# Six look-up steps in four heads, the last table turned between pieces of the last layer, and three leaves in eight of the last two tables on ScalarE

## What was changed

The pace of the look-ups beside the heads goes from five to six steps in four heads, and to two in each slot after the heads (it was three). In the last two of the eight tables leaves 3, 5 and 7 go to ScalarE, the rest stay on GpSimd. On VectorE the low parts of the last layer's first eight pieces are taken one a slot from the 30th slot on, and no longer after all slots; the low parts of the other pieces stand behind more of the second layer norm. On TensorE the last table's two halves, which were turned before the second tile's output projection, are turned between the first pieces of the last layer (ScalarE's copies alike), and the small turn for the norm test stands earlier. Further, the first query chunk's sums lie in a bank of their own, so the first key chunk does not wait for its copy; in each third slot of a group, ScalarE copies projected queries or keys ahead of the next exponentials.

```diff
--- before.py
+++ after.py
@@ -90,8 +90,8 @@
 DQ_FIRST = 3
 DQ_BEFORE = DQ_FIRST * DQ_OPS - 3
 LOOKS_BEFORE_LOW = 5
-DQ_FOUR_SLOTS = 5
-DQ_SLOT_LATE = 3
+DQ_FOUR_SLOTS = 6
+DQ_SLOT_LATE = 2
 DQ_AHEAD = 2
 LEAVES = SPAN // 2
 WIDE_BITS = 8
@@ -157,6 +157,8 @@
 
 def leaf_engine(o, j):
 
+    if o >= OTILES - 2:
+        return BY_SCALAR if j in (3, 5, 7) else BY_POOL
     if (o, j) >= (DQ_FIRST - 1, LEAVES // 2):
         return BY_POOL
     return (BY_SCALAR, BY_POOL)[j % 2]
@@ -172,7 +174,7 @@
     late = [(o, j) for o in range(DQ_FIRST - 1, OTILES) for j in range(LEAVES)
             if (o, j) >= (DQ_FIRST - 1, LEAVES // 2) and leaf_engine(o, j) == BY_SCALAR]
     return [(o, j) for o, j in late
-            if 1 + next((i for i in range(HEADS) if dq_until(i - 1) >= leaf_after(o, j)), HEADS) - 1 == s]
+            if next(i for i in range(SLOTS) if dq_until(i - 1) >= leaf_after(o, j)) + j // 2 == s]
 
 
 def by_vector(n):
@@ -402,6 +404,8 @@
         def proj_bank(m):
             return k_ps[:, 0:QN] if m == Q else k_ps[:, :]
 
+        first_q = q_ps[:, 0:QN]
+
         def projected(g, m):
 
             return qk[:, g % 2, 0:QN] if m == Q else qk[:, g % 2, QN:QN + SEQ]
@@ -640,7 +644,7 @@
 
                     for t in range(OWN):
                         act.wait_ge(scores_done[t], (g - 1) * GH)
-                act.activation(projected(g, m), proj_bank(m), ACT.Identity, bias=bias[:, m, g:g + 1],
+                act.activation(projected(g, m), proj_bank(m) if g or m else first_q, ACT.Identity, bias=bias[:, m, g:g + 1],
                                scale=SCALE if m == K else 1.0).then_inc(qk_kept, 1)
 
             def leaf(o, j):
@@ -725,10 +729,14 @@
 
             exponentials(0)
             for s in range(SLOTS):
+                if s % GH == 2:
+                    for g, m in qk_parts_of_slot(s):
+                        keep_projected(g, m)
                 if s % GH != GH - 1 and s < HEADS:
                     exponentials(s + 1)
-                for g, m in qk_parts_of_slot(s):
-                    keep_projected(g, m)
+                if s % GH == 0:
+                    for g, m in qk_parts_of_slot(s):
+                        keep_projected(g, m)
                 for number, kind, index in fills_of_slot.get(s, []):
                     if kind == "group":
                         spread_inverse(index)
@@ -750,9 +758,6 @@
                     leaf(o, j)
                 if HEADS - 4 <= s < HEADS + 4:
                     split_piece(F_CHUNK + s - HEADS + 4)
-            for s in (SLOTS, SLOTS + 1):
-                for use in fills_of_slot[s]:
-                    weights_turned(*use)
             def x1_hi(t):
                 for half in range(2):
                     bank = banks[TURN_BANKS[2 * t + half]]
@@ -764,13 +769,16 @@
                 act.activation(squares[t], x1n[t], ACT.Square, accum_out=norm_sq[:, t:t + 1])\
                     .then_inc(squares_done, 1)
 
-            for n in range(F_CHUNK + KT, F_CHUNK + KT + 4):
-                split_piece(n)
             x1_hi(0)
             square(0)
-            for n in range(F_CHUNK + KT + 4, F_CHUNK + KT + 6):
+            for s in (SLOTS, SLOTS + 1):
+                for use in fills_of_slot[s]:
+                    weights_turned(*use)
+            for n in range(F_CHUNK + KT, F_CHUNK + KT + 2):
                 split_piece(n)
             x1_hi(1)
+            for n in range(F_CHUNK + KT + 2, F_CHUNK + KT + 6):
+                split_piece(n)
             square(1)
             for n in range(F_CHUNK + KT + 6, F_CHUNK + PIECES):
                 split_piece(n)
@@ -984,6 +992,8 @@
                             .then_inc(tr_free, 1)
                 if s < HEADS:
                     look_up(min(dq_until(s - 1) + 1, dq_until(s)))
+                if HEADS - 3 <= s < HEADS + 5:
+                    split_lo(dve, F_CHUNK + s - HEADS + 3)
                 if s % GH >= 2 and s + GH < HEADS:
                     maximum(s // GH + 1, s % GH - 2)
                 if s % GH == GH - 1 and s < HEADS:
@@ -1016,21 +1026,15 @@
                     dve.tensor_tensor(x1T_lo[cols], banks[TURN_BANKS[2 * t + half]].rearrange("p (k t) -> p k t", k=4),
                                       x1T_hi[cols].bitcast(F32), ALU.subtract).then_inc(x_lo_done, 1)
 
-            for n in range(F_CHUNK, F_CHUNK + KT):
-                split_lo(dve, n)
             x1_statistics(0)
             x1_normalize(0)
+            x1_lo(0)
+            x1_statistics(1)
+            x1_normalize(1)
             for n in range(F_CHUNK + KT, F_CHUNK + KT + 2):
                 split_lo(dve, n)
-            x1_lo(0)
-            for n in range(F_CHUNK + KT + 2, F_CHUNK + KT + 4):
-                split_lo(dve, n)
-            x1_statistics(1)
-            x1_normalize(1)
-            for n in range(F_CHUNK + KT + 4, F_CHUNK + KT + 6):
-                split_lo(dve, n)
             x1_lo(1)
-            for n in range(F_CHUNK + KT + 6, F_CHUNK + PIECES):
+            for n in range(F_CHUNK + KT + 2, F_CHUNK + PIECES):
                 split_lo(dve, n)
 
             dve.wait_ge(squares_done, OWN)
@@ -1127,7 +1131,8 @@
                 kt, part = divmod(i, 3)
                 w = ((w_hi, w_hi, w_lo)[part])[pair_home(qk_chunk(n))]
                 xt = (xT_hi, xT_lo, xT_hi)[part]
-                return pe.matmul(proj_bank(n % 2)[:, t0:t1], w[:, kt * P:(kt + 1) * P], xt[:, kt, t0:t1],
+                bank = proj_bank(n % 2) if n else first_q
+                return pe.matmul(bank[:, t0:t1], w[:, kt * P:(kt + 1) * P], xt[:, kt, t0:t1],
                                  start=start, stop=(i == STEPS - 1 and t1 == (QN if n % 2 == Q else SEQ)))
 
             def scores(g, t):
@@ -1220,7 +1225,6 @@
                 turn_x(t)
             chunk(qk_chunk(K))
 
-            pe.wait_ge(qk_kept, 1)
             for i in range(STEPS):
                 project_step(K, i, 0, QN, i == 0)
             pe.wait_ge(x_lo_done, 2 * TILES)
@@ -1306,14 +1310,14 @@
                     output_half(*piece)
 
             output_step(7, 0)
-            for s in (SLOTS, SLOTS + 1):
-                for number, kind, index in fills_of_slot[s]:
-                    turn_weights(number, index)
             for kt in range(4, KT - 1):
                 output_step(kt, 1)
 
             def turn_x1(t):
                 pe.wait_ge(xn_done, TILES + t + 1)
+                if t:
+
+                    pe.wait_ge(tr_free, turned("weights", (OTILES - 1, 1)))
                 for half in range(2):
                     for i in range(4):
                         at = (4 * half + i) * P
@@ -1325,22 +1329,24 @@
             turn_x1(0)
             output_step(KT - 1, 1)
             pe.wait_ge(x_lo_done, 2 * (TILES + 1))
-            for n in range(F_CHUNK, F_CHUNK + KT + 2):
+            for n in range(F_CHUNK, F_CHUNK + KT):
                 token_layer(n, 0)
+                if n in (F_CHUNK + 1, F_CHUNK + 3):
+                    for number, kind, index in fills_of_slot[SLOTS + (n - F_CHUNK) // 2]:
+                        turn_weights(number, index)
             turn_x1(1)
-            for n in range(F_CHUNK + KT + 2, F_CHUNK + KT + 6):
+            for n in range(F_CHUNK + KT, F_CHUNK + KT + 2):
                 token_layer(n, 0)
             pe.wait_ge(x_lo_done, 2 * (TILES + OWN))
             for n in range(F_CHUNK, F_CHUNK + KT):
                 token_layer(n, 1)
-            for n in range(F_CHUNK + KT + 6, F_CHUNK + PIECES):
+
+            pe.wait_ge(worst_done, 1)
+            pe.transpose(banks[2][0:1, 0:P], worst, ident[:, :]).then_inc(worst_turned, 1)
+            for n in range(F_CHUNK + KT + 2, F_CHUNK + PIECES):
                 token_layer(n, 0)
             for n in range(F_CHUNK + KT, F_CHUNK + PIECES):
                 token_layer(n, 1)
-                if n == F_CHUNK + KT:
-
-                    pe.wait_ge(worst_done, 1)
-                    pe.transpose(banks[2][0:1, 0:P], worst, ident[:, :]).then_inc(worst_turned, 1)
 
             def wide():
                 for o in range(OTILES):
```

## The program it belongs to

```python
def reference(x, Wq, bq, Wk, bk, Wv, bv, Wo, bo, qweight, lut4, lut8, bias):
    # x: (4, 512, 1024) f32; 32 heads of 32; Wq, Wk, Wv, Wo: (1024, 1024)
    def attention(x):
        q = (x @ Wq.T + bq).reshape(b, l, h, hd).transpose(0, 2, 1, 3)
        ...                                      # k, v alike
        scores = einsum('bhqd,bhkd->bhqk', q, k) / sqrt(hd)
        scores = where(causal, scores, -inf)
        out = einsum('bhqk,bhkd->bhqd', softmax(scores), v)
        return out.transpose(0, 2, 1, 3).reshape(b, l, d) @ Wo.T + bo
    def ffn(x):
        # each weight's code: one bit from each of 4 (or 8) bit planes of qweight
        # (8, 1024, 32) int32; dense weight = its row's look-up table at that code
        w_l = dequant_kbit(qweight, lut4, 4)     # lut4: (1024, 16)
        w_h = dequant_kbit(qweight, lut8, 8)     # lut8: (1024, 256)
        mask = norm(x, axis=-1) > 64.0
        return where(mask[..., None], x @ w_h.T, x @ w_l.T) + bias
    x = x + attention(layernorm(x))
    x = x + ffn(layernorm(x))
    return x
```

## Baseline

| | before |
|---|---|
| median of 3 runs | 276.2 us (275.86 to 276.46) |
| the profiled execution | 276.43 us |
| its span on the slowest core | 274.6 us (the others from 271.7 us) |
| granted TensorE clock of the cores | 0.961 to 0.971 |
| TensorE matmuls busy | 236.6 us (86%) |
| VectorE busy | 212.9 us (78%) |
| ScalarE busy | 145.8 us (53%) |
| GpSimd busy | 127.8 us (47%) |

### Profiler output for the unedited kernel

One profiled execution on the slowest core, in us unless ns is written; L12 is line 12 of the kernel. 1 busy time (PEld: TensorE's weight loads), 2 busy tenths in 40 slices (PEclk: granted clock), 3 DMA queues, 4 the chain that ended last, 5 costly groups with the idle time before them and its releaser, 6 DMA issues.

```text
span 274.6 us, 4038 instructions; the slowest of 8 cores (271.7 to 274.6 us)
## 1 busy us (share of the span) xinstructions
PE 236.6 (86%) x1465; PEld 175.6 (64%) x1465; DVE 212.9 (78%) x338; ACT 145.8 (53%) x291; POOL 127.8 (47%) x81
## 2 busy tenths in 40 slices
PE   0277999999979999999999999998999901999990
PEld 0277987888856878687687868864564401458880
DVE  1789699999974969597796959876999868897231
ACT  1335471632484959788696958667694300442200
POOL 4142540992918178706394085706293994003000
PEclk9999999999999999999999999999999975599996
DMA  8699334022312213212040222009500006104331
GB/s 162 209 249 322 104 86 153 2 86 76 115 48 79 86 68 82 85 49 105 2 164 2 76 79 77 11 8 252 203 0 0 0 0 119 36 0 79 76 113 47
DMA packets 12119, 24.11 MB, mean 88 GB/s; under 512 B 6176, under 2 KB 6176, under 8 KB 12096
## 3 DMA queue, kind: packets, MB, share of 16 engines
q1 hardware_dynamic: 11456, 21.58, 25.1%
q0 software_dynamic: 640, 2.23, 5.1%
HBM read 22.75 MB, written 1.05 MB: 87 GB/s over the span
## 4 chain that ended last, share of the span: by engine, by line
PE 68%; DVE 12%; POOL 7%; ACT 6%; issue 3%; DMA 2%; DVEq 0%; ACTq 0%
PE k_ps L1130 21%; PE pt_ps L1161 6%; POOL look L555 5%; PE pt_ps L1208 4%; PE second_ps L1208 4%; PE second_ps L1253 4%; PE second_ps L1151 4%; DVE look L872 4%; PE second_ps L1271 3%; PE tr_ps L1172 3%; PE tr_ps L1188 2%; PE k_ps L1253 2%; PE q_ps L1208 2%; PE first_ps L1208 2%; PE tr_ps L1208 2%
## 5 line engine op out<-in xcount | busy, mean ns | idle before, releaser
L555 POOL TENSOR_SCALAR look<-masks,lut_diff,lut 128x1024 f32<-128x1024 uint16 x41 | 88.4, 2167 | 42.1 <-DVE masks L888 25.1
L1130 PE MATMUL k_ps<-xT_hi,w_hi 128*128 128x256 f32 (+1 forms) x136 | 47.9, 352 | 5.4 <-ACT qk L643 3.1
L1130 PE MATMUL k_ps<-xT_hi,w_lo 128*128 128x256 f32 (+1 forms) x136 | 45.4, 334 | 0.0
L1130 PE MATMUL k_ps<-xT_lo,w_hi 128*128 128x256 f32 (+1 forms) x136 | 45.4, 334 | 0.0
L872 DVE COPY_PREDICATED ffn_w<-masks,look 128x1024 int32<-128x1024 uint16 x24 | 42.3, 1763 | 0.8
L667 ACT ACTIVATE probs<-probs,neg_max 128x256 f32<-128x256 f32 x64 | 38.7, 608 | 3.8 <-DVE neg_max L848 3.8
L872 DVE COPY_PREDICATED look<-masks,look 128x1024 int32<-128x1024 uint16 x24 | 36.2, 1510 | 3.3 <-POOL look L555 2.2
L675 ACT ACTIVATE turned_probs<-pt_ps 128x768 f32<-128x768 f32 x32 | 25.9, 808 | 24.0 <-PE pt_ps L1161 23.9
L848 DVE CUSTOM_DVE_ANT_0 probs<-second_ps,hidden 128x256 f32<-128x256 f32 (+1 forms) x32 | 16.6, 555 | 24.1 <-issue 11.8
L1130 PEld LDWEIGHTS k_ps<-xT_hi,w_hi 128*128 128x128 f32 x136 | 26.6, 195 | 10.5 <-issue 6.8
L1161 PEld LDWEIGHTS pt_ps<-ident,probs 128*128 128x128 f32 x192 | 21.4, 141 | 10.6 <-issue 10.4
(11 more groups left out here) (200 smaller groups left out, 501.8 us busy)
## 6 DMA issues: line engine op xcount, KB each, us to landing
early<-w_chunks SPq DMA_DIRECT2D x16, 512.0 KB, 3.6
w_raw<-w_chunks SPq DMA_DIRECT2D x12, 512.0 KB, 3.7
ffn_w<-x SPq DMA_DIRECT2D x4, 512.0 KB, 5.3
late<-w_chunks SPq DMA_DIRECT2D x2, 512.0 KB, 5.9
last<-w_chunks SPq DMA_DIRECT2D x2, 512.0 KB, 10.7
late<-x SPq DMA_DIRECT2D x2, 512.0 KB, 11.4
late<-bo POOLq DMA_DIRECT2D x2, 512.0 KB, 6.2
late<-fbias POOLq DMA_DIRECT2D x2, 512.0 KB, 5.3
```

The lines of the kernel that those rows point to most:

```text
L555: pool.tensor_scalar(look_buffer(o, j).bitcast(F32), low_bit, lut_diff[:, o, j:j + 1], lut[:, o, 2 * j:2 * j + 1], ALU.mult, ALU.add).then ...
L1130: return pe.matmul(proj_bank(n % 2)[:, t0:t1], w[:, kt * P:(kt + 1) * P], xt[:, kt, t0:t1], start=start, stop=(i == STEPS - 1 and t1 == (Q ...
```

## Expected

Bound: VectorE's last table, waiting on GpSimd's leaves, holds up TensorE and the residual add. Sum: 13.3 - 1.2 - 2 - 0.5 + 0.5, or 10.1 us less: 266.1 us, range 262 to 271 us.

## Measured

Run time went down by 6.2%.

The changed kernel takes 258.94 us (258.7 to 259.11, 4 runs) against 276.14 us of the kernel before: ratio 0.9376, 95% interval 0.936 to 0.9392. The slowest core's span is 256.9 us, 17.7 us less.

The account below looks back on a forecast made before the run.

Parts of the forecast that it names:

- what bounds the stage: Before the residual add: TensorE idles 12.6 us until VectorE's last table, VectorE waits for GpSimd's leaves; first piece 8.4 us after the add.
- the three causes that the prediction named: At the stage's end: look-ups run ahead, GpSimd loses six leaves, last table's turn no longer before the rest of the projection.
- the time of the add: Residual add at about 223 us, 13.3 us earlier; VectorE fits 12 us of selects and 5 us of low parts into idle time.
- a second fall of the clock: While the normalization runs, TensorE idles some 5 us, which may lower its clock again: +2 us.
- two half tables turned between the pieces: In the last layer, turning two half tables between the pieces on TensorE costs 1.2 us.
- The strongest way to the other side: In the heads, GpSimd or VectorE becomes the pace and slots stretch, only spreading idle time: 277 us; slower given 0.04.
- half clock of before: After its idle time TensorE returns at about half speed, granted clock 0.63 and 0.52 of full between 220 and 240 us.

## Afterwards

### Why the kernel got faster by more than was predicted

**Main cause.** The gain is idle time of VectorE, filled with look-ups. Up to the residual add VectorE does the same 299 instructions in both kernels, busy for 193.2 us before and 192.7 us after; its idle time among them fell from 43.0 to 26.0 us, and the add starts 17.6 us earlier (236.28 and 218.72 us). From the add to the end of the span it is 38.3 us before and 38.2 us after. With five look-up steps in four heads VectorE came early to the masked scores and waited 24.0 us there; with six it waits 9.1 us. The change of pace alone, made to the kernel before, brought 11.2 of the 17.2 us (265.1 us): VectorE's idle time up to the add fell to 27.2 us, while the same instructions were busy for 3.1 us longer. All the rest of the change without the pace brought 3.0 us (273.35 us).

**Right: what bounds the stage.** The prediction said that TensorE's idle 12.6 us ended with VectorE's last table, that the residual add comes earlier once VectorE's look-ups do, and that the last layer's first piece follows the add by 8.4 us (8.2 us measured). A run with filler matmuls in TensorE's idle time left the add at 236.3 us, though the last table's turn slipped to 241.3 us. So of the three causes that the prediction named, one had no part in the add: that the last table's turn stands ahead of the rest of the projection.

**Wrong by 4.3 us, the step that failed: the time of the add.** It was put at 223 us, as VectorE would have to take 17 us more work (six selects of 2 us and eight low parts) into 18 to 19 us of idle time between 100 and 219 us. It came at 218.7 us. The work was put too high: in the kernel before, the six selects left at 219 us take 8.5 us, not 12, as five of them take 1.3 us each, and with the low parts it is 13.2 us. Some of these rows of the kernel before (two of the selects, then six of the low parts):

```profile
219.76 1.29 DVE L872 COPY_PREDICATED look<-masks,look 128x1024 int32<-128x1024 uint16 x1 [1.12 <-POOL look L555]
221.09 1.98 DVE L872 COPY_PREDICATED ffn_w<-masks,look 128x1024 int32<-128x1024 uint16 x1
...
231.47 3.68 DVE L425 TENSOR_TENSOR w_lo<-ffn_w,w_hi 128x512 fp32r<-128x512 f32 x6
```

Up to 218.72 us VectorE is busy for 180.1 us before and 192.7 us after, 12.6 us more. And the room was put too low: of these 12.6 us, 8.4 us went into idle time behind 100 us, 3.2 us into the stretch from 80 to 100 us (7.0 us idle before, 3.8 after), and 1.0 us into that from 20 to 80 us, where the first query chunk got a bank of its own and TensorE's 1.2 us wait for a copy at 25.5 us is gone. The waits ahead of the masked scores are no fixed property of the heads: they end when the scores come, so work put in front of them takes their place. It did so here without holding TensorE up, which finished the first tile's projection 1.7 us earlier than before.

**Wrong by 2 us: a second fall of the clock.** The prediction had TensorE idle for some 5 us while the norm runs. It was idle for 1.73 us and the clock stayed at 1.00, as six float32 matmuls of the second tile's projection (5.3 us at full clock, from 217.25 to 222.56 us) run beside the norm. This follows from the first miss: with the add 4.3 us later the wait would have been about 6 us, an estimate from these rows. The fall itself is real, only just not met: with all late leaves on GpSimd the add came 2.4 us later, TensorE was idle for 4.44 us, the turn of the normalized tokens took 1.97 us in place of 1.09, and the kernel 263.7 us, 4.7 us more, of which 2.0 us lie behind the add. So nearly half of what the leaves on ScalarE are worth comes from there; that it is the clock is read from the longer matmuls in that run, and no run took the clock's fall away alone. The Trainium skill, page "TensorE: Matmul & The Clock Gate", section "What's actually happening", says that a block that watches TensorE's recent activity lets its array run at 2.4 or at 1.2 GHz. The trace agrees: on the slowest core of each run the same eight transposes took 1.09 us behind waits of 0.9 to 1.7 us, and 1.97 us behind waits of 4.4 and 8.5 us.

**Wrong by 1.2 us: a gain left out at the end.** The prediction set 1.2 us for two half tables turned between the pieces against the gain. That cost came, 1.3 us with all that was moved in this stretch: from the first piece to VectorE's last sum it is 24.8 us after and 23.4 us before. What had no term is that the last outputs leave earlier: from the start of the last sum to the span's end it is 5.2 us after and 6.4 us before. The norm test's turn is taken earlier, and the first outputs are stored from 243.2 us on, 8.6 us ahead of the last sum, and no longer 3.7 us (264.4 and 268.2 us); that the earlier stores are the reason is read from these rows. The two parts cancel on the slowest core, so it is luck that from the first piece to the end it is 29.9 us before and after.

**The last table between the pieces brought nothing that can be seen.** With the whole tail as before, and all else changed, the kernel took 258.8 us against 258.9: there the turn costs TensorE nothing, but low parts stand ahead of the add (0.7 us later) and the outputs leave late (0.8 us), and this balances the 1.4 us by which the stretch of the pieces is shorter without the table. The table is done at 217.6 us in the changed kernel, when TensorE is through with the first tile's projection at 217.4 us; there is no long wait left to avoid. The old place of the turn together with the new places of the low parts and of the norm test was not run.

**The sum.** 10.1 us forecast, plus 4.3 us for the add, 2 us for the clock and 1.2 us at the end, makes 17.6 us; the spans show 17.7 us and the times 17.2 us.

**The strongest way to the other side did not come.** The prediction's worst case was that GpSimd or VectorE would become the pace of the heads and stretch them. TensorE finished the first tile's projection at 217.4 us, 1.7 us earlier than before (219.1 us). 13.8 us of idle time are left on VectorE between 80 and 210 us; whether a still faster pace would fit, no run shows.

**What the half clock of before was worth: next to nothing.** It looked like a loss of some 4 us. But in the kernel before, the first piece comes 8.23 to 8.26 us behind the add on seven of eight cores, and 8.46 us on the slowest; in the changed kernel, where the projection and the turn run at full clock, it is 8.22 to 8.24 us. Filling TensorE's idle time with 11.2 us of matmuls made the kernel 2.8 us slower (278.9 us). On four of eight cores the projection then ran at full clock and ended early, TensorE waited 3.0 us for the norm, and the clock fell there, on the path; on the other four the clock fell within the projection all the same, and from the add to the end they took 37.4 to 37.6 us (37.0 to 38.3 us before).

**Open.** The split of the 6.3 us between the kernel with the pace alone (265.1 us) and the one with the tail as before but all else changed (258.8 us) was not measured part by part: putting the leaves back on GpSimd in the changed kernel costs 4.7 us, and what is left for the first query chunk's own bank and the earlier copies of queries and keys in the heads is only argued from the idle time at 20 to 80 us.

### What to carry to other kernels

For an engine that is late at the end of a stage, take its ledger from the start of the span to the instruction that matters: count, busy, idle. If the count and the busy time are fixed, the idle time is what can be won, and waits for another engine in the middle of it are room for later work. When an engine must wait a little for a chain, look at what it does just before: a few microseconds later in the chain can cost twice, once as time and once as TensorE's clock. And a change of order whose wait another part of the change has already removed is worth nothing on top of it.

### What the runs showed of the hardware

A full clock off the path can hurt. In one execution of the kernel before with 11.2 us of filler matmuls, four cores whose projection ran at full clock waited 2.98 to 3.00 us ahead of the turn and took 1.43 to 1.97 us for its eight transposes; the four whose clock had fallen within the projection waited 1.29 to 1.35 us and took 1.09 or 1.10 us.

The length of the wait alone does not settle what the clock does. In the kernel before with the new pace alone, all eight cores waited 2.98 to 3.00 us at this place. Five took 1.57 to 1.97 us for the transposes, two took 1.10 us with the clock falling behind them, and one took 1.09 us with the clock at 1.00 from 229 to 240 us.

GpSimd and VectorE slow each other. In the kernel before, a leaf took 2.21 us on average while VectorE worked (13.24 us for six), and 1.19 us when VectorE waited for it; a select took 2.17 us beside a leaf and 1.30 us when GpSimd had none. Not each select beside a leaf is longer, though: two that had waited for a leaf took 1.29 us while the next leaf ran, and that leaf took longer. Four lines of the timeline of before, a leaf with such a select, and a leaf and a select without a neighbour:

```profile
219.66 4.44 POOL L555 TENSOR_SCALAR look<-masks,lut_diff,lut 128x1024 f32<-128x1024 uint16 x2
219.76 1.29 DVE L872 COPY_PREDICATED look<-masks,look 128x1024 int32<-128x1024 uint16 x1 [1.12 <-POOL look L555]
...
226.34 1.19 POOL L555 TENSOR_SCALAR spare<-masks,lut_diff,lut 128x1024 f32<-128x1024 uint16 x1
...
228.94 1.30 DVE L872 COPY_PREDICATED look<-masks,look 128x1024 int32<-128x1024 uint16 x1
```

The Trainium skill, page "SBUF — State Buffer", section "Who interferes with whom", says that a VectorE instruction with two inputs from SBUF contends with a GpSimd instruction that reads SBUF. The select has two such inputs (mask and source), and the trace agrees: 2.17 against 1.30 us for the select, or 2.2 against 1.19 us for the leaf. So an estimate of moved VectorE work should say which neighbour it will have. With six more leaves on GpSimd, VectorE's own busy time up to the add was 2.6 us longer (195.3 and 192.7 us).
